# A sequential memory scan: three Horner elements from an immediate zero in place of two from a value in memory

## The diff under test

The scan for `arg` gets three elements and starts from an immediate zero: root * 0 + vv, then root * vv - 2p, then times root plus q. For that vv has to stand in memory just ahead of -2p and q just behind it. The nine results are written at every other place of the row, vv is laid into a gap beside them, and the kept q into the next gap. `res` has a row for every step in place of four rows in turn, `carry` loses its column, and GpSimd's change of units, one operation on three neighbours, becomes one on two and one on one.

```diff
-        ROOT_AT, LEAST_AT, RESULT_AT = 0, 1, 2
-        MINUS_2P, Q_AT, U_AT, TAU_AT = RESULT_AT + 1, RESULT_AT + 4, RESULT_AT + 7, RESULT_AT + 8
-        Q_KEPT, RES_COLS = RESULT_AT + 10, RESULT_AT + 11
+        ROOT_AT, LEAST_AT, UNREAD_AT, RESULT_AT, RES_COLS = 0, 1, 2, 3, 20
+        MINUS_2P, Q_AT, U_AT, TAU_AT = (RESULT_AT + 2 * n for n in (1, 4, 7, 8))
+        VV_AT, Q_KEPT = MINUS_2P - 1, MINUS_2P + 1
...
-                ... res=sb("res", [128, 4, RES_COLS]),
-                arg=sb("arg", [128, 2, 2]),
+                ... res=sb("res", [128, SEQ + 1, RES_COLS]),
+                arg=sb("arg", [128, 2, 3]),
...
-            act.activation(g.carry[:, 0:SEQ, VV_AT], bank_s[0][:, 0:SEQ], ACT.Copy).then_inc(md_act, 1)
+            act.activation(g.res[:, 1:SEQ, VV_AT], bank_s[0][:, 1:SEQ], ACT.Copy).then_inc(md_act, 1)
...
-            dve.tensor_tensor(g.poly[:, t % 2, CARRIED:CARRIED + SLOTS + 1:SLOTS], g.res[:, (t - 1) % 4, U_AT:TAU_AT + 1],
+            dve.tensor_tensor(g.poly[:, t % 2, CARRIED:CARRIED + SLOTS + 1:SLOTS], g.res[:, t - 1, U_AT:TAU_AT + 1:TAU_AT - U_AT],
                               g.carry[:, t, ONE_AT:EPS_AT + 1], ALU.mult).then_inc(scan_ready, 1)
...
-                now, before = g.res[:, t % 4, :], i // STEPS
+                now, before = g.res[:, t, :], i // STEPS
...
-                dve.tensor_tensor_scan(now[:, RESULT_AT:RESULT_AT + RESULTS], g.w_now[:, i % 4, :], g.poly[:, t % 2, SLOTS - 1::SLOTS], 0.0,
+                dve.tensor_tensor_scan(now[:, RESULT_AT:RESULT_AT + 2 * RESULTS - 1:2], g.w_now[:, i % 4, :], g.poly[:, t % 2, SLOTS - 1::SLOTS], 0.0,
                                        ALU.mult, ALU.add).then_inc(scanned, 1)
...
-                    dve.tensor_tensor_scan(now[:, Q_KEPT - 1:Q_KEPT + 1], now[:, MINUS_2P:MINUS_2P + 1].to_broadcast([128, 2]),
+                    dve.tensor_tensor_scan(now[:, UNREAD_AT:Q_KEPT + 1:Q_KEPT - UNREAD_AT], now[:, MINUS_2P:MINUS_2P + 1].to_broadcast([128, 2]),
                                            now[:, LEAST_AT:Q_AT + 1:Q_AT - LEAST_AT], g.carry[:, t, BOUND_AT:BOUND_AT + 1], ALU.mult, ALU.max)\
...
-                    dve.wait_ge(units_done, c)
+                    dve.wait_ge(units_done, 2 * c)
                 dve.wait_ge(root_and_q, 2 * t)
-                dve.tensor_tensor_scan(g.arg[:, t % 2, :], now[:, ROOT_AT:ROOT_AT + 1].to_broadcast([128, 2]),
-                                       now[:, MINUS_2P:Q_KEPT + 1:Q_KEPT - MINUS_2P], g.carry[:, t, VV_AT:VV_AT + 1], ALU.mult, ALU.add)\
+                dve.tensor_tensor_scan(g.arg[:, t % 2, :], now[:, ROOT_AT:ROOT_AT + 1].to_broadcast([128, 3]),
+                                       now[:, VV_AT:Q_KEPT + 1], 0.0, ALU.mult, ALU.add)\
                     .then_inc(arg_done, 1)
...
-                units = g.carry[:, border:border + 2, :].rearrange("p t a -> p (t a)")[:, VV_AT:VV_AT + 3]
-                pool.tensor_tensor(units, units, f2.to_broadcast([128, 3]), ALU.mult).then_inc(units_done, 1)
+                units, norm = g.carry[:, border + 1, ONE_AT:EPS_AT + 1], g.res[:, border, VV_AT:VV_AT + 1]
+                pool.tensor_tensor(units, units, f2.to_broadcast([128, 2]), ALU.mult).then_inc(units_done, 1)
+                pool.tensor_tensor(norm, norm, f2, ALU.mult).then_inc(units_done, 1)
```

More of the change, by code:

```diff
@@ L205, in build @@
         ANSWERS = slice(F_Y, F_Y + 3, 2)
-        ONE_AT, EPS_AT, BOUND_AT, VV_AT = 0, 1, 2, 3
+        ONE_AT, EPS_AT, BOUND_AT = 0, 1, 2
         def mid_buffers():
@@ L213, in mid_buffers @@
             return dict(
-                fac=sb("fac", [128, PAIRS_HELD, FAC_COLS]), w_rows=sb("w_rows", [128, 2 * STEPS + 1, ROW]), carry=sb("carry", [128, SEQ + 1, 4]),
+                fac=sb("fac", [128, PAIRS_HELD, FAC_COLS]), w_rows=sb("w_rows", [128, 2 * STEPS + 1, ROW]), carry=sb("carry", [128, SEQ + 1, 3]),
                 w_now=sb("w_now", [128, 4, RESULTS]), terms=sb("terms", [128, SEQ + 2, ROW]),
@@ L223, in mid_buffers @@
                 e_scaled=sb("e_scaled", [128, MEM]),
-                vv=sb("vv", [128, SEQ]), poly=sb("poly", [128, 2, RESULTS * SLOTS]), res=sb("res", [128, 4, RES_COLS]),
-                arg=sb("arg", [128, 2, 2]), bound=sb("bound", [128, SEQ]), wc=sb("wc", [128, 2, STEPS]),
+                vv=sb("vv", [128, SEQ]), poly=sb("poly", [128, 2, RESULTS * SLOTS]), res=sb("res", [128, SEQ + 1, RES_COLS]),
+                arg=sb("arg", [128, 2, 3]), bound=sb("bound", [128, SEQ]), wc=sb("wc", [128, 2, STEPS]),
                 f=sb("f", [128, 2]), f2=sb("f2", [128, 2]), m=sb("m", [64, DIM]),
@@ L518, in mid_start_dve @@
             dve.reciprocal(g.carry[:, 0:SEQ, BOUND_AT], g.bound[:, :]).then_inc(md_dve, 1)
-            dve.tensor_copy(g.arg[:, 0, 1:2], vv[:, 0:1]).then_inc(md_dve, 1)
+            dve.tensor_copy(g.arg[:, 0, 2:3], vv[:, 0:1]).then_inc(md_dve, 1)
             need("first")
@@ L526, in carry @@
             if t > STEPS and t % STEPS == 1:
-                dve.wait_ge(units_done, t // STEPS)
-            dve.tensor_tensor(g.poly[:, t % 2, CARRIED:CARRIED + SLOTS + 1:SLOTS], g.res[:, (t - 1) % 4, U_AT:TAU_AT + 1],
+                dve.wait_ge(units_done, 2 * (t // STEPS))
+            dve.tensor_tensor(g.poly[:, t % 2, CARRIED:CARRIED + SLOTS + 1:SLOTS], g.res[:, t - 1, U_AT:TAU_AT + 1:TAU_AT - U_AT],
                               g.carry[:, t, ONE_AT:EPS_AT + 1], ALU.mult).then_inc(scan_ready, 1)
@@ L616, in scan_dve @@
                 if o == FACTOR_AT and c + 1 < NCH:
-                    root = g.res[:, (t - 1) % 4, ROOT_AT:ROOT_AT + 1]
+                    root = g.res[:, t - 1, ROOT_AT:ROOT_AT + 1]
                     border = g.carry[:, STEPS * (c + 1), BOUND_AT:BOUND_AT + 1]
@@ L636, in scan_dve @@
             dve.wait_ge(root_and_q, 2 * SEQ - 1)
-            dve.reciprocal(g.f[:, (NCH - 1) % 2:(NCH - 1) % 2 + 1], g.res[:, SEQ % 4, ROOT_AT:ROOT_AT + 1]).then_inc(f_done, 1)
+            dve.reciprocal(g.f[:, (NCH - 1) % 2:(NCH - 1) % 2 + 1], g.res[:, SEQ, ROOT_AT:ROOT_AT + 1]).then_inc(f_done, 1)
             dve.wait_ge(f_done, NCH)
@@ L714, in row_of_w @@
                 act.activation(g.w_rows[:, t % (2 * STEPS), :].rearrange("p (a b) -> p a b", b=SLOTS)[:, :, 1:3],
-                               g.arg[:, t % 2, 1:2].unsqueeze(2).to_broadcast([128, POLYS, 2]), ACT.Sqrt).then_inc(w_row_done, 1)
+                               g.arg[:, t % 2, 2:3].unsqueeze(2).to_broadcast([128, POLYS, 2]), ACT.Sqrt).then_inc(w_row_done, 1)
             act.wait_ge(md_dve, STARTS)
             for t in range(SEQ + 1):
-                now, c = g.res[:, t % 4, :], t // STEPS
+                now, c = g.res[:, t, :], t // STEPS
                 if t:
@@ L728, in scan_act @@
                 act.activation(g.w_now[:, t % 4, :].rearrange("p (a b) -> p a b", b=3)[:, :, 0:2],
-                               g.arg[:, t % 2, 1:2].unsqueeze(2).to_broadcast([128, 3, 2]), ACT.Sqrt).then_inc(scan_ready, 1)
+                               g.arg[:, t % 2, 2:3].unsqueeze(2).to_broadcast([128, 3, 2]), ACT.Sqrt).then_inc(scan_ready, 1)
                 if t % STEPS == STEPS - 1 and c + 1 < NCH:
@@ L732, in scan_act @@
                     act.activation(g.w_rows[:, 2 * STEPS, :].rearrange("p (a b) -> p a b", b=SLOTS)[:, :, 1:3],
-                                   g.arg[:, t % 2, 1:2].unsqueeze(2).to_broadcast([128, POLYS, 2]), ACT.Sqrt, scale=g.f2[:, c % 2:c % 2 + 1])\
+                                   g.arg[:, t % 2, 2:3].unsqueeze(2).to_broadcast([128, POLYS, 2]), ACT.Sqrt, scale=g.f2[:, c % 2:c % 2 + 1])\
                         .then_inc(wf_done, 1)
@@ L752, in scan_pool @@
             for buffer, value in ((g.ones[:, :], 1.0), (g.ke[:, :, :], 0.0), (g.kk[:, 0:1], 0.0), (g.kk2[:, 0:2], 0.0), (g.ze2[:, 0:1], 0.0),
-                                  (g.e32[:, :, STEPS:], 1.0), (g.res[:, :, :], 0.0), (g.m[:, :], 0.0)):
+                                  (g.e32[:, :, STEPS:], 1.0), (g.res[:, 0, :], 0.0), (g.m[:, :], 0.0)):
                 pool.memset(buffer, value).then_inc(cleared, 1)
```

## The computation

```python
def step(M, kv):
    k_t, v_t = kv
    v_pred = jnp.einsum('bf,bfd->bd', k_t, M)
    surprise = jnp.linalg.norm(v_t - v_pred, axis=-1, keepdims=True)
    delta = k_t[:, :, None] * v_t[:, None, :]
    M = M + eta_c[None, :, None] * surprise[:, :, None] * delta
    return (_ln2(M), None)
...
x = x + 0.5 * ffn_stack(layernorm(x))
x = x + attn(layernorm(x))      # k = phi(..), v, q; the steps above; x + out
x = x + 0.5 * ffn_stack(layernorm(x))
```

## Where the time went without the edit

| | |
|---|---|
| time, median of 3 runs | 813.38 us |
| profiled execution | 813.64 us, span 811.9 us (slowest core) |
| first and last start of L566 | 285.5 and 550.2 us |
| VectorE, ScalarE, GpSimd busy in the whole span | 626.6, 517.6, 337.3 us |
| ScalarE idle ahead of L728, for `arg` | 88.0 us in 255 times |
| chain that ended last | issue 30%, VectorE 26%, GpSimd 19%, TensorE 17%, ScalarE 4% |

### Profiler output for the unedited kernel

The page is one execution under the profiler, slowest core; times in us unless marked ns, Lnnn a source line. Parts: engine busy times, 40 slices in busy tenths (PEclk is TensorE's granted clock), DMA queues, the critical chain, the costliest instruction groups (busy, mean ns, idle before and its releaser), DMA issues.

```text
span 811.9 us, 25431 instructions; the slowest of 8 cores (804.3 to 811.9 us)
## 1 busy us (share of the span) xinstructions
PE 720.7 (89%) x9149; PEld 521.2 (64%) x9149; DVE 626.6 (77%) x2654; ACT 517.6 (64%) x1514; POOL 337.3 (42%) x617
## 2 busy tenths in 40 slices
PE   5788999899998789988999889989799999899997
PEld 2466666666666566666677667764466666666666
DVE  4577777777772689999999999994677777777773
ACT  3477777777883645555555555553577787787883
POOL 2454555455453643233233332221455555445440
PEclk9899999999998955555555555556999999999999
DMA  5745454535453000000000000000344454545220
GB/s 146 205 99 143 105 143 112 157 104 143 106 141 87 0 1 1 2 1 1 1 2 1 1 1 2 1 2 7 86 112 138 110 140 124 146 110 137 75 59 8
DMA packets 45606, 60.01 MB, mean 74 GB/s; under 512 B 9004, under 2 KB 27560, under 8 KB 45480
## 3 DMA queue, kind: packets, MB, share of 16 engines
q1 hardware_dynamic: 45480, 58.38, 27.1%
HBM read 34.26 MB, written 0.13 MB: 42 GB/s over the span
## 4 chain that ended last, share of the span: by engine, by line
issue 30%; DVE 26%; POOL 19%; PE 17%; ACT 4%; DMA 1%; POOLq 0%; SPq 0%; DVEq 0%; ACTq 0%
POOL turned L1535 11%; DVE fac L538 8%; DVE poly L534 5%; POOL diff L1529 4%; PE bank_o L690 3%; DVE res L597 3%; DVE res L566 3%; PE bank_p L995 2%; DVE poly L528 2%; PE bank_t L1087 2%; POOL turned L1541 2%; DVE arg L625 1%; DVE prod L1371 1%; PE bank_p L1010 1%; DMA wqkv<-in_w_qkv 1%
## 5 line engine op out<-in xcount | busy, mean ns | idle before, releaser
L690 PE MATMUL bank_o<-terms,ones 128*128 128x28 f32 x512 | 159.1, 405 | 29.1 <-POOL terms L816 17.9
L690 PEld LDWEIGHTS bank_o<-terms,ones 128*128 128x128 f32 x512 | 128.2, 311 | 76.3 <-POOL terms L816 45.4
L1535 POOL TENSOR_TENSOR turned<-prod 128x512 f32<-128x512 f32 x96 | 120.4, 1274 | 49.5 <-DVE prod L1371 49.5
L995 PE MATMUL bank_p<-wqkv,xs 128*128 128x512 f32 x240 | 121.1, 618 | 6.2 <-DVE prod L1371 3.3
L816 POOL TENSOR_TENSOR terms<-fac 128x12 f32<-128x12 f32 x254 | 54.6, 215 | 167.3 <-DVE fac L538 166.2
L728 ACT ACTIVATE w_now<-arg 128x6 f32<-128x6 f32 x256 | 53.2, 208 | 88.8 <-DVE arg L625 88.0
L1529 POOL TENSOR_TENSOR diff<-diff,rnorm 128x512 f32<-128x512 f32 x48 | 50.0, 1042 | 123.0 <-DVE diff L1399 123.0
L1367 DVE TENSOR_TENSOR prod<-bank_p,rots 128x512 f32<-128x512 f32 x96 | 65.7, 684 | 31.2 <-ACT sq L1209 30.9
L1541 POOL TENSOR_TENSOR turned<-turned,rnorm 128x512 f32<-128x512 f32 x48 | 50.0, 1042 | 74.6 <-ACT rnorm L1217 71.1
L722 ACT ACTIVATE res<-res 128x1 f32<-128x1 f32 x256 | 51.9, 203 | 44.6 <-DVE res L566 18.7
L995 PEld LDWEIGHTS bank_p<-wqkv,xs 128*128 128x128 f32 x240 | 42.0, 192 | 51.1 <-issue 28.8
(11 more groups left out here) (232 smaller groups left out, 1518.3 us busy)
## 6 DMA issues: line engine op xcount, KB each, us to landing
v<-v_rows SPq DMA_DIRECT2D x360, 65.0 KB
wqkv<-in_w_qkv SPq DMA_DIRECT2D x36, 512.0 KB, 4.8
wo<-in_w_o SPq DMA_DIRECT2D x12, 512.0 KB, 5.9
w<-in_w SPq DMA_DIRECT2D x12, 341.0 KB
scale_in<-in_scales SPq DMA_DIRECT2D x12, 128.0 KB, 3.0
w<-in_w SPq DMA_DIRECT2D x12, 128.0 KB
const<-in_consts SPq DMA_DIRECT2D x2, 256.0 KB, 8.8
w<-in_w SPq DMA_DIRECT2D x12, 42.5 KB
```

What stands on the lines that cost most here:

```text
L690: pe.matmul(bank_o[t % 2][:, 0:ROW], g.ones[:, :], g.terms[:, t, :], start=True, stop=True).then_inc(coef_full, 1)
L995: pe.matmul(fill_bank[i][:, :], xs[:, HALF * j:HALF * j + HALF], wqkv[:, p, at:at + GROUP], start=True, stop=True).then_inc(proj_full, 1)
L1535: pool.tensor_tensor(turned[:, n, :], prod[:, n % 2, 0, :], prod[:, n % 2, 1, :], ALU.add).then_inc(turned_done, 1)
```

## Forecast, written ahead of the run

Bound: the sequential stage's VectorE-ScalarE chain, 1.04 us a step, with VectorE nearly full. Gain at most 12.7 us, at least 5, less about 1 for coefficient waits and GpSimd; 7 expected, giving 806.3 us, range 800.5 to 811.

## Measured

Run time stayed within half a per cent, down by 0.39%.

In runs side by side the kernel before took 813.08 us and the changed one 810.9 us (medians of 12 each); the ratio is 0.9961, 95% interval 0.9943 to 0.9978. That is a gain of 0.4% (0.2 to 0.6%), 2 to 5 us, where 7 us were forecast.

The account below looks back on a forecast made before the run.

Parts of the forecast that it names:

- A starting value read from memory costs 50 ns: Scan of `arg`, sequential stage: 221 ns from memory; three elements from an immediate about 170 ns, at most 12.7 us over 255.
- The half of a step from the nine-element scan to `arg`: Sequential stage: this part of the 1.04 us step is kept by VectorE's instruction order and stays the same.
- VectorE's own order: VectorE's in-order issue from `arg` through the polynomials to the held answers' update: gains only some 0.02 us a step.
- The lower bound of 5 us: Least gain in the sequential stage, if VectorE's instruction order decides: 255 x 0.02 us, before deductions.
- Some steps wait for coefficients and give little: Waits for TensorE ahead of L534, 4.7 us idle in all: with GpSimd's added operation, about 1 us off the gain.
- GpSimd's extra operation: One more small GpSimd operation in each of 15 chunks, counted with the coefficient waits at about 1 us.
- The other side: Spaced writes or reads cost VectorE 20 ns or more a scan, adding 256 x 0.02: 818 us; slower by over 0.5%: 0.06.

## Looking back

### Why the gain was 4.1 us and not 7: the prediction, point by point

The main cause: TensorE is nearly full in the sequential stage, and in the steps behind a fold or a piece (the two other sorts of its matmuls there) the coefficients come when its queue is through, not when the shortened chain asks for them. The scan of `arg` got 59 ns shorter (221 to 162), and the stage (first to last start of the nine-element scan) only 4.1 us, from 264.8 to 260.6, or 16 ns a step. With the coefficients' matmul reading bf16 halves in both kernels, which halves its records, the same change takes 256.1 us to 241.7, 14.4 us or 56 ns a step: 10.2 us had been taken back by waits for coefficients. With the coefficients left in fp32 and only the pieces and folds made light, the change is worth 11.6 us (256.0 to 244.4). So 7.5 of the 10.2 us are TensorE's load by pieces and folds. The other 2.8 went to three steps around the change of units. In the one that lost most of it (the last step of a chunk, 0.11 of 0.20 us) TensorE was idle for 0.6 us until GpSimd's product came, and then its row took 0.63 us.

*A starting value read from memory costs 50 ns, and an immediate one saves them in spite of a third element.* Right, and a little small: 59 ns. With the starting value put back in memory in the changed kernel the stage was 264.8 to 265.0 us, and with the immediate start alone in the kernel before 260.4 to 260.6. The immediate start is the whole of the gain. The Trainium skill, page "VectorE: DVE Perf Modes", section Scalar operands, says that a scalar operand is a constant or one value per partition that is read; the traces here put 59 ns between the two for this scan.

*The half of a step from the nine-element scan to `arg` doesn't change.* Right: 0.51 us in both kernels, in the step compared at position 3 of a chunk (the fourth of its 16).

*VectorE's own order gains only 0.02 us a step.* Wrong. What follows `arg` started 0.14 us behind it before and 0.08 after, so this order gained the same 0.06 as the latency. I had taken the interval behind another immediate scan (0.12) for it; that scan has 28 elements and reads some of its data from PSUM, and no run shows which of the two makes the difference. The lower bound of 5 us, "where VectorE's order decides", was thus too low by far: with light coefficients VectorE was busy for 198.5 and 198.4 of 200 us in the two kernels, and the gain was 14.4 us.

*Some steps wait for coefficients and give little, which with GpSimd's operation takes about 1 us and leaves 7.* This is the step that failed: the term for the waits was next to nothing, and it was 10.2 us. I took the 4.7 us of idle ahead of the polynomials as a fixed share of steps and made hardly any allowance. But a step that waits isn't merely one that gives little: its wait ends at a time that TensorE sets, so the time saved in the free steps ahead of it is added to its wait. In the changed kernel the idle ahead of the polynomials was 11.5 us in the same 200 us. The step at position 3 of a chunk grew from 1.255 to 1.357 us, that at 7 from 1.065 to 1.153, while free ones fell by 0.05; the first four steps of a chunk took 4.28 us together in both kernels. The sign of it stood in the profile of before, over 300 to 500 us (busy us and times of PE, PEld, DVE, ACT, POOL, then granted clock):

```profile
300.00:500.00 200.00, 179.23 (x577) 137.75 (x577) 194.20 (x1410) 101.56 (x591) 64.42 (x286) 0.50 0.00 1
```

TensorE was busy for 179 of 200 us, at a granted clock of 0.50 (1.2 GHz), and in the timeline its rows stand without a gap from the second step of a chunk to the sixth. In a chunk of 16.6 us its coefficient rows cover 9.47 us (0.56 us a row where other work follows at once, 0.63 alone) and pieces and folds 5.47 more: 14.94 in all. I had read only VectorE's idle column, which showed 4.7 us of 200.

*GpSimd's extra operation costs something, within that 1 us.* It cost nothing visible: with it and with the old scan the stage was as before within 0.2 us.

*The other side, spread results that slow a scan: 818 us.* It didn't come. The scan that writes them took 173 ns against 174.

The two wrong terms worked against each other (14 us gross where I had 5 to 12.7, and 10 us given back where I had nearly nothing), so it is luck that 806.3 us isn't far from the 810.9 measured; the forecast of a gain over 0.5% was wrong even so. Of the whole kernel's 2 to 5 us, the stage shows 4.1; the rest of the program differs by less than its own scatter.

### What to carry to other kernels

Before pricing a shorter link of a loop, list for each engine what it must do per round and put it beside the length of the round; an engine at 90%, as TensorE here (179 of 200 us), can be the limit already in the rounds where its load is above the mean, though the mean leaves a tenth free. A saving counts from one fixed point to the next: time saved ahead of an operand that comes at a time of its own is paid back in that wait. And in a chain of small VectorE scans, a starting value that can be made an element of the data, with an immediate zero ahead of it, is worth more than the element it adds (here 59 ns, net of that element).

### What the runs showed of the hardware

- This scan, started from a value in memory with two elements, takes 59 ns more than started from an immediate zero with three (221 and 162 ns), and the next instruction starts 0.06 us later (0.14 and 0.08 us behind it). The third element costs 3 ns at most (161 against 164 ns in the median).
- For a scan, writing nine fp32 results at every other place instead of side by side changed nothing (174 and 173 ns).
- The same 128x28 product is two records of 405 ns in fp32, started 0.56 us ahead of the next work, and one of 206 ns from bf16 halves, all at a granted clock of 0.50. The Trainium skill, page "FP8 and Floating Point Precision", section TensorE Precision Notes, says that true fp32 takes four passes through the array. The trace shows two records to one; it doesn't show passes.
- A wait can be put down to the wrong releaser. In the changed kernel 5.0 us of the idle ahead of the polynomials (L534) were put down to ScalarE's row of w (L714). With the coefficients' matmul made light the idle ahead of L534 in the whole stage fell from 16.3 to 2.4 us, and ScalarE's work was the same.
